# Score matmuls of a graph attention kernel in four column strips of 32 keys

## The chip, the cores and the metric

The kernel runs on one core of one Trainium2 chip. The metric is the device time in microseconds (us) of one execution. Three runs of the kernel before gave 11669.21, 11680.18 and 11687.5 us, so the median is 11680.18 us. The profiled execution that all rows below come from has a span of 11670.5 us.

## The reference

The input is x (3327 x 128), a dense adjacency matrix adj (3327 x 3327) and the weights Wq, Wk, Wv (1024 x 128 each) and Wo. The core of the computation:

```python
h = jnp.maximum(_layernorm(x), 0.0)
q = (h @ Wq.T).reshape(d, n, heads)      # d = 128, n = 3327, heads = 8
k = (h @ Wk.T).reshape(d, n, heads)
v = (h @ Wv.T).reshape(d, n, heads)
a = jnp.einsum('dnh,dmh->dnm', q, k) * d ** -0.5
a = jax.nn.softmax(a + adj + adj, axis=2)
out = jnp.einsum('dnm,dmh->dnh', a, v).reshape(n, heads * d)
return x + out @ Wo.T
```

There are 128 attention problems (one for each d), each over 3327 queries and 3327 keys with 8 numbers a row. The same bias, twice adj, is added in all of them.

## The kernel before

`prepare` computes q, k and v. It stores q and k as three bf16 pieces each, so that products of pieces add up to fp32 precision in one contraction of 75 rows (`KR`). `attend` does the attention, and `project` the last matmul and the addition. Nearly all of the time is in `attend`.

The queries are cut in 4 parts (`PARTS`) of 834 (`W`), and for each part the transposed bias, 26 tiles (`NT`) of 128 keys x 834 queries in fp32, stays on chip. Inside a part a loop runs over the 128 problems, two in one pass (`pair`, `b`). One problem in one part is called a batch here; there are 4 x 128 = 512 batches, of 26 key tiles each.

For one key tile `t` the engines do this:

- TensorE (`score`, line 677) makes the 128 x 834 scores in PSUM with two matmuls (`SEGS`), of 512 and of 322 queries. The stationary operand is 75 rows x 128 keys in bf16, loaded ahead of each of the two.
- For three tiles of four (kind "d"), VectorE adds the bias to the scores and writes them to SBUF (line 749); ScalarE then takes the exponential of three such tiles at once (line 800, 2502 elements a partition).
- For each fourth tile (kind "g"), ScalarE takes the exponential straight from PSUM (line 806) and GpSimd multiplies it with the exponential of the bias (line 829).
- TensorE (`weigh`, line 696) multiplies the exponentials with the values, which have 9 columns (8 and a column of ones). The 834 queries are cut in `CH` = 4 pieces of 208 or 209, each of which goes to a column strip of its own of the array (`tile_position=(0, 32 * c)`) and to PSUM partitions 32c to 32c+8 of one bank. The operands are fp32, and each of the four calls is two matmul instructions with a weight load each, so there are 8 pairs for a tile.

Scores have three PSUM slots of two banks (`SLOTS`). The scores of a tile wait until the tile before in the same slot, three tiles ago, was read: by VectorE (`biased`, line 673) or by ScalarE (`exped`, line 675). TensorE's program is written out by hand in steps of two tiles: the scores of tiles s+9 and s+10 (`AHEAD` = 9), then the values of two tiles of which the exponentials are done. Before each wait whose value is held in a register, TensorE's sequencer runs one register operation (lines 673, 675, 689, 692). Once in a batch, ScalarE copies the sums out of PSUM (line 789). A second path, for inputs whose scores are not bounded, is in the program too and is not run on these inputs.

The step's order in the code is this:

```python
for s in range(0, len(steps), 2):
    for nxt in (s + AHEAD, s + AHEAD + 1):
        score(...)
    for b, k in steps[s:s + 2]:
        weigh(pair, b, k)
```

Of the kernel before, what the change touches and what calls it, by code (L numbers as in the profile page):

```python
# [9 lines left out]
P = 128  # L10
# [7 lines left out]
RT = (W + P - 1) // P  # L18
RLAST = W - (RT - 1) * P
CH = 4  # L20
CHS = [W * c // CH for c in range(CH + 1)]
CHW = max(CHS[c + 1] - CHS[c] for c in range(CH))
VC = H + 1
# [504 lines left out]
def attention_programs(nc, sem, path, adj, qk_d, shift_d, v_d, o_d, bias, nat, keys, queries, values, xd, xg,  # L528
# [53 lines left out]
    def sync(sp):  # L582
# [10 lines left out]
        def attend_part(part, last=False):  # L593
# [13 lines left out]
            def store(pair, b):  # L607
                d = pair * 2 + b
                sp.wait_ge(acc_free[b], part * HALF + pair + 2)
                for c in range(CH):  # L610
                    w = CHS[c + 1] - CHS[c]
                    sp.dma_start(o_d[:, bass.ds(d * N + part * STEP + CHS[c], w)],
                                 attended[b][32 * c:32 * c + VC, 0:w]).then_inc(out_stored[b], 16)
# [22 lines left out]
        for b in range(2):  # L636
            sp.wait_ge(out_stored[b], 16 * CH * HALF * PARTS + START)

    def tensor(pe):
        with pe.Fori(0, PARTS) as part:  # L640

            pe.wait_ge(biased, part * (nd * D) + START)
            for b in range(2):
                pe.wait_ge(acc_free[b], part * HALF + 1)
            for j in range(RT):
                rows = rows_of[j]
                tile = part * RT + j
                if path.factored:
                    pe.wait_ge(nat_exp, tile + 1)
                pe.wait_ge(nat_ready, tile + 1)  # L650
                for k, (t0, n) in enumerate(GROUPS):

                    pe.wait_ge(copied, tile * NG + k + 1)
                    for t in range(t0, t0 + n):
                        cols = min(P, N - t * P)
                        last = nc.tensor.transpose(group_bank(k)[0:cols, P * (t - t0):P * (t - t0) + rows],  # L656
                                                   nat[j % 4][0:rows, t * P:t * P + cols], ident[0:rows, 0:rows])
                    last.then_inc(turned, 1)
            if not path.factored:
                find_maxima_tensor(pe, part)  # L660

            pe.wait_ge(copied, (part + 1) * (NG * RT) + NG)

            def score(pair, b, t, first=False):
                before = (part * D + pair * 2 + b)
                if t == 0:
                    pe.wait_ge(qk_loaded[b], (part * HALF + pair + 1) * (16 * BATCH_DMAS))

                holder, batches = path.slot_holder(t)
                batches = before - batches  # L670
                if not (first and t < SLOTS):
                    if path.kind[holder] == "d":
                        pe.wait_ge(biased, batches * nd + path.before(holder, "d") + 1 + START)
                    else:
                        pe.wait_ge(exped, batches * ne + path.exped_with(holder))
                for a, w in SEGS:
                    last = nc.tensor.matmul(scores[:, path.slot(t), a:a + w], keys[b][:, t * P:(t + 1) * P],  # L677
                                            queries[b][:, a:a + w], start=True, stop=True)
                last.then_inc(scored, 1)

            def weigh(pair, b, k):
                before = (part * D + pair * 2 + b)
                t = path.order[k]
                if k == 0:
                    pe.wait_ge(v_loaded[b], (part * HALF + pair + 1) * 16)

                    pe.wait_ge(acc_free[b], part * HALF + pair + 1)
                if path.kind[t] == "d":
                    pe.wait_ge(exped, before * ne + path.exped_with(t))
                    e = xd[:, path.buffer(b, t), :]  # L690
                else:
                    pe.wait_ge(factored, before * ng + path.before(t, "g") + 1 + START)
                    e = xg[:, path.buffer(b, t), :]
                for c in range(CH):
                    w = CHS[c + 1] - CHS[c]
                    last = nc.tensor.matmul(acc[32 * c:32 * c + VC, b, 0:w], values[b][:, t * VC:(t + 1) * VC],  # L696
                                            e[:, CHS[c]:CHS[c + 1]], start=(k == 0), stop=(k == NT - 1),
                                            tile_position=(0, 32 * c))
                last.then_inc(weighed, 1)

            AHEAD = path.ahead
            steps = [(b, t) for b in range(2) for t in range(NT)]
            for t in range(AHEAD):
                score(0, 0, t, first=True)
            with pe.Fori(0, HALF - 1) as pair:
                for s in range(0, len(steps), 2):

                    for nxt in (s + AHEAD, s + AHEAD + 1):
                        if nxt < len(steps):
                            score(pair, *steps[nxt])  # L710
                        else:
                            score(pair + 1, *steps[nxt - len(steps)])
# [4 lines that stand above are left out]
                    if nxt < len(steps):  # L717
                        score(HALF - 1, *steps[nxt])
                for b, k in steps[s:s + 2]:
                    weigh(HALF - 1, b, k)  # L720
# [31 lines left out]
    def group_bank(k):  # L752
        return banks[:, k, :] if k < 6 else acc[:, k - 6, :]
# [10 lines left out]
    def scalar(act):  # L764
# [5 lines left out]
        with act.Fori(0, PARTS) as part:  # L770
# [14 lines left out]
            def take(pair, b):  # L785

                act.wait_ge(weighed, (part * D + pair * 2 + b + 1) * NT + CREDIT)
                act.wait_ge(out_stored[b], (part * HALF + pair) * (16 * CH) + START)
                nc.scalar.copy(attended[b][0:96 + VC, :], acc[0:96 + VC, b, 0:CHW]).then_inc(acc_free[b], 1)  # L789
# [68 lines left out]
    def find_maxima_tensor(pe, part):  # L858
        with pe.Fori(0, D) as d:
            seen = part * D + d  # L860

            pe.wait_ge(copied, (part + 1) * (NG * RT) + NG)
            pe.wait_ge(m_loaded, (seen + 1) * (16 * 2 * SPLIT))

            pe.wait_ge(m_zeroed, part + 1)
            for t in range(NT):

                pe.wait_ge(m_added, seen * NT + max(t - SLOTS + 1, 0) + START)
                for a, w in SEGS:
                    last = nc.tensor.matmul(scores[:, t % SLOTS, a:a + w], keys[0][:, t * P:(t + 1) * P],  # L870
                                            queries[0][:, a:a + w], start=True, stop=True)
                last.then_inc(m_scored, 1)

            pe.wait_ge(m_run, (seen + 1) * NT + START)
            for r in range(RT):
                w = rows_of[r]
                last = nc.tensor.transpose(banks[0:w, r // 4, P * (r % 4):P * (r % 4 + 1)], run[:, r * P:r * P + w],
                                           ident[:, :])
            last.then_inc(m_turned, 1)
            pe.wait_ge(m_column, seen + 1)  # L880
            nc.tensor.transpose(acc[0:RT, 0, 0:P], cmax, ident[:, :]).then_inc(m_row, 1)
# [215 lines left out]
```

## Time and profile before

| | |
|---|---|
| median of three runs | 11680.18 us |
| span of the profiled execution | 11670.5 us |
| TensorE matmuls busy | 11323.6 us (97%), 135154 instructions |
| TensorE weight loads busy | 4566.6 us (39%), 135154 instructions |
| VectorE busy | 10517.9 us (90%) |
| ScalarE busy | 10532.2 us (90%) |
| GpSimd busy | 5865.1 us (50%) |
| mean DMA traffic | 46 GB/s |

Busy time of an engine is the union of its instructions, as the profiler places them. A matmul's record reaches from its start to a modelled end after the last column has left the array, so the records of matmuls that stream one after the other overlap, and the busy share of TensorE does not say how much of the time it streams. The starts of the records do.

### The profile page before, as it was taken

The page shows a single profiled execution, that of the slowest core. Times are in us where ns is not written, and L with a number is a line of the kernel's source. Part 1 is how long each engine was busy: PE and PEld are TensorE (multiplying, and loading weights), DVE is VectorE, ACT ScalarE, POOL GpSimd, SP SyncE. Part 2 cuts the span into 40 slices and gives each one's busy share as a digit, 9 for nine tenths or more (in the row PEclk, how much of TensorE's full clock was granted, in tenths as well). Part 3 has the DMA queues.
Part 4 walks back from the last instruction along what each step waited for, and adds up shares of the span by engine and source line. Part 5 has one row for each costly group of instructions (what it writes and reads, how often), then busy time and mean ns, then how long its engine had stood idle before and what let it go on. Part 6 is the DMA issues. An engine that isn't in the chain of part 4 may idle for free. (4 is left out here: it accounts for less than half of the span.)

```text
span 11670.5 us, 371828 instructions
## 1 busy us (share of the span) xinstructions
PE 11323.6 (97%) x135154; PEld 4566.6 (39%) x135154; DVE 10517.9 (90%) x10586; ACT 10532.2 (90%) x7639; POOL 5865.1 (50%) x3135
## 2 busy tenths in 40 slices
PE   5799999999899999999989999999998999999998
PEld 3333333333333333333333333333333333333334
DVE  7799999999899999999989999999998999999997
ACT  5799999999899999999979999999998999999996
POOL 4355555555355555555535555555554555555553
PEclk9899999999999999999999999999999999999999
DMA  8211111111211111111121111111111111111112
GB/s 268 73 36 34 36 35 35 36 35 35 67 34 36 35 35 36 34 36 36 34 66 34 36 35 35 36 35 35 36 51 50 34 36 36 34 36 36 34 36 85
DMA packets 326818, 531.75 MB, mean 46 GB/s; under 512 B 40015, under 2 KB 282198, under 8 KB 319958
## 3 DMA queue, kind: packets, MB, share of 16 engines
q1 hardware_dynamic: 326750, 530.76, 13.8%
q8 instruction: 53, 0.87, 0.0%
q14 instruction: 15, 0.12, 0.0%
HBM read 437.70 MB, written 92.91 MB: 45 GB/s over the span
## 5 line engine op out<-in xcount | busy, mean ns | idle before, releaser
L749 DVE TENSOR_TENSOR arena<-scores,arena 128x834 f32<-128x834 f32 x10240 | 10052.3, 1022 | 929.6 <-PE scores L677 733.7
L829 POOL TENSOR_TENSOR arena<-arena 128x834 f32<-128x834 f32 x3072 | 5747.5, 1871 | 5532.4 <-ACT arena L806 5532.4
L800 ACT ACTIVATE arena<-arena 128x2502 f32<-128x2502 f32 (+1 forms) x3584 | 7780.3, 2185 | 0.0
L696 PE MATMUL acc<-arena,values 128*9 128x208 f32 (+1 forms) x106496 | 5961.4, 341 | 1.6 <-ACT arena L800 1.6
L677 PE MATMUL scores<-queries,keys 75*128 75x512 bf16 (+1 forms) x26624 | 5918.9, 343 | 6.1 <-ACT arena L762 5.5
L696 PEld LDWEIGHTS acc<-arena,values 128*9 128x9 f32 x106496 | 2281.2, 89 | 3165.1 <-issue 1592.3
L677 PEld LDWEIGHTS scores<-queries,keys 75*128 75x128 bf16 x26624 | 2019.7, 98 | 3508.6 <-issue 1449.1
L806 ACT ACTIVATE arena<-scores 128x834 f32<-128x834 f32 x3072 | 2663.9, 867 | 737.8 <-PE scores L677 737.3
L656 PE MATMUL scores<-ident,nat 128*128 128x128 f32 x384 | 59.9, 326 | 181.3 <-ACT arena L760 93.6
L233 POOL TENSOR_TENSOR arena<-nat,arena 128x1024 bf16<-128x1024 f32 x52 | 110.7, 2130 | 144.3 <-ACT arena L315 144.3
L789 ACT COPY attended_sb<-acc 105x209 f32<-105x209 f32 x512 | 168.0, 328 | 5.8 <-PE acc L696 5.8
L269 PE MATMUL scores<-arena 128*128 128x512 f32 x208 | 103.9, 624 | 34.6 <-DVE nat L374 34.0
L731 DVE TENSOR_REDUCE small<-nat 128x1 f32<-128x3327 f32 x16 | 57.8, 3613 | 85.9 <-DMA nat<-in_adj 85.9
L656 PEld LDWEIGHTS scores<-ident,nat 128*128 128x128 f32 x384 | 53.9, 170 | 187.2 <-ACT arena L760 96.0
L776 ACT ACTIVATE nat<-nat 128x768 f32<-128x768 f32 x16 | 13.5, 843 | 121.3 <-DVE nat L734 121.3
L315 ACT CAST arena<-nat 128x1024 bf16<-128x1024 f32 x52 | 54.5, 1048 | 55.0 <-DVE nat L374 54.9
L379 DVE TENSOR_REDUCE arena<-nat 128x128 f32<-128x1024 f32 x52 | 100.3, 1928 | 0.0
L1045 ACT COPY arena<-scores 128x1024 f32<-128x1024 f32 x26 | 26.3, 1013 | 69.9 <-PE scores L1012 69.9
L760 ACT COPY arena<-scores 128x512 f32<-128x512 f32 (+1 forms) x168 | 79.4, 579 | 0.0
L275 PE MATMUL scores<-arena 128*128 128x128 f32 x416 | 53.2, 281 | 23.3 <-DVE arena L383 23.3
L374 DVE SCALAR_TENSOR_TENSOR nat<-scores,arena 128x1024 f32<-128x1024 f32 x52 | 63.4, 1218 | 9.4 <-ACT nat L312 9.4
L656 PE MATMUL scores<-ident,arena 128*128 128x128 f32 (+1 forms) x288 | 42.1, 308 | 29.0 <-ACT arena L760 28.7
(79 smaller groups left out, 748.8 us busy)
## 6 DMA issues: line engine op xcount, KB each, us to landing
keys<-qk_pieces SPq DMA_DIRECT2D x1536, 156.0 KB
queries<-qk_pieces SPq DMA_DIRECT2D x1536, 39.1 KB
values<-values SPq DMA_DIRECT2D x512, 117.0 KB, 4.9
qk_pieces<-arena SPq DMA_DIRECT2D x13, 3072.0 KB, 15.0
values<-arena SPq DMA_DIRECT2D x26, 1152.0 KB, 7.1
nat<-in_adj SPq DMA_DIRECT2D x16, 1663.5 KB, 17.1
attended<-attended_sb SPq DMA_DIRECT2D x1024, 7.3 KB
attended<-attended_sb SPq DMA_DIRECT2D x1024, 7.3 KB
```

The source lines that it names most:

```text
L233: nc.gpsimd.tensor_tensor(pieces[b][:, 2, m, :, a, :], by_feature(rest[2 * a + m]), pieces[b][:, 1, m, :, a, :], ALU.subtract).then_inc(th ...
L269: last = nc.tensor.matmul(banks[:, 2 * m + s, :], h_t[a], w_t[m][:, 4 * s:4 * s + 4, :].rearrange("p h g -> p (h g)"), start=True, stop=True)
L379: nc.vector.reduce_sum(norm[b][:, m, a, :], square[m].rearrange("p (h g) -> p g h", g=P), axis=AX.X).then_inc(normed[m], 1)
L656: last = nc.tensor.transpose(group_bank(k)[0:cols, P * (t - t0):P * (t - t0) + rows], nat[j % 4][0:rows, t * P:t * P + cols], ident[0:rows ...
L677: last = nc.tensor.matmul(scores[:, path.slot(t), a:a + w], keys[b][:, t * P:(t + 1) * P], queries[b][:, a:a + w], start=True, stop=True)
L696: last = nc.tensor.matmul(acc[32 * c:32 * c + VC, b, 0:w], values[b][:, t * VC:(t + 1) * VC], e[:, CHS[c]:CHS[c + 1]], start=(k == 0), sto ...
L749: nc.vector.tensor_tensor(xd[:, path.buffer(b, t), :], scores[:, path.slot(t), 0:W], bias[:, t, :], ALU.add).then_inc(biased, 1)
L760: return copy(bias[:, t0:t0 + n, j * P:j * P + rows], bank[:, 0:n, 0:rows])
L789: nc.scalar.copy(attended[b][0:96 + VC, :], acc[0:96 + VC, b, 0:CHW]).then_inc(acc_free[b], 1)
L800: nc.scalar.activation(e, e, ACT.Exp).then_inc(exped, 1)
L806: nc.scalar.activation(xg[:, first, :], scores[:, path.slot(t), 0:W], ACT.Exp).then_inc(exped, 1)
L829: nc.gpsimd.tensor_tensor(e[:, :], e[:, :], bias[:, t, :], ALU.mult).then_inc(factored, 1)
```

## The change

Each of the two score matmuls of a tile is made as four matmuls. The matmul of strip `c` has as its stationary operand 32 of the tile's 128 keys, sits in the array's columns 32c to 32c+31, and writes PSUM partitions 32c to 32c+31 of the same slot. All four have the same queries as moving operand. The order of strips is inside that of segments. Waits, the semaphore on the last matmul and everything else stay as they were.

```diff
@@ -18,6 +18,7 @@
 CH = 4
+QR = P // CH
 CHS = [W * c // CH for c in range(CH + 1)]
@@ -674,8 +675,11 @@
                 for a, w in SEGS:
-                    last = nc.tensor.matmul(scores[:, path.slot(t), a:a + w], keys[b][:, t * P:(t + 1) * P],
-                                            queries[b][:, a:a + w], start=True, stop=True)
+                    for c in range(CH):
+                        last = nc.tensor.matmul(scores[QR * c:QR * (c + 1), path.slot(t), a:a + w],
+                                                keys[b][:, t * P + QR * c:t * P + QR * (c + 1)],
+                                                queries[b][:, a:a + w], start=True, stop=True,
+                                                tile_position=(0, QR * c))
                 last.then_inc(scored, 1)
```

## Rows read from the trace of the kernel before

**Rows 1.** Stages: start:end, length, busy us (instructions) by engine, granted clock, DMA share, GB/s.

```profile
0.00:390.00 390.00, 195.15 (x864) 116.42 (x864) 289.06 (x228) 190.15 (x252) 117.67 (x63) 0.85 0.73 240
390.00:3126.00 2736.00, 2735.52 (x33218) 1072.82 (x33216) 2511.82 (x2560) 2555.41 (x1791) 1436.82 (x768) 1.00 0.11 36
3126.00:3345.00 219.00, 182.16 (x1992) 85.27 (x1996) 175.41 (x154) 167.99 (x163) 78.04 (x42) 0.90 0.20 63
```

**Rows 2.** The same view, a steady stretch of 1400 us inside the first part.

```profile
1200.00:2600.00 1400.00, 1400.00 (x17039) 549.55 (x17028) 1286.15 (x1311) 1308.60 (x917) 735.24 (x393) 1.00 0.10 35
```

**Rows 3.** Who waited for whom in that stretch: total us, times, longest us.

```profile
POOL arena L829 <- ACT arena L806: 665.5, 393, 3.0
...
PEld scores L677 <- DVE arena L749: 114.3, 327, 0.4
ACT arena L806 <- PE scores L677: 91.6, 328, 0.5
PEld acc L696 <- ACT arena L800: 89.6, 260, 0.3
DVE arena L749 <- PE scores L677: 89.0, 393, 0.3
```

**Rows 4.** Matmuls in order of time: start, length of the merged run, line, count.

```profile
2001.18 0.88 PE L677 MATMUL scores<-queries,keys 75*128 75x512 bf16 x4
2001.99 0.90 PE L696 MATMUL acc<-arena,values 128*9 128x208 f32 x16
2002.82 0.88 PE L677 MATMUL scores<-queries,keys 75*128 75x512 bf16 x4
```

**Rows 5.** The same, cut short after one, two and three score matmuls and four value matmuls.

```profile
2001.18 0.39 PE L677 MATMUL scores<-queries,keys 75*128 75x512 bf16 x1
2001.18 0.53 PE L677 MATMUL scores<-queries,keys 75*128 75x512 bf16 x2
2001.18 0.74 PE L677 MATMUL scores<-queries,keys 75*128 75x512 bf16 x3
2001.99 0.36 PE L696 MATMUL acc<-arena,values 128*9 128x208 f32 x4
```

**Rows 6.** Groups of that stretch by form: count, busy us, mean ns of one.

```profile
L749 DVE TENSOR_TENSOR arena<-scores,arena 128x834 f32<-128x834 f32 x1311 | 1286.9, 1022 | 114.0 <-PE scores L677 89.0
...
L829 POOL TENSOR_TENSOR arena<-arena 128x834 f32<-128x834 f32 x393 | 735.2, 1871 | 665.5 <-ACT arena L806 665.5
...
L677 PEld LDWEIGHTS scores<-queries,keys 75*128 75x128 bf16 x3408 | 258.1, 97 | 446.5 <-issue 185.2 <-DVE arena L749 114.3 <-ACT arena L806 23.3
L800 ACT ACTIVATE arena<-arena 128x1668 f32<-128x1668 f32 x66 | 104.5, 1584 | 0.0
```

**Rows 7.** ScalarE in order of time, somewhat more than one batch.

```profile
2005.10 0.87 ACT L806 ACTIVATE arena<-scores 128x834 f32<-128x834 f32 x1 [0.23 <-PE scores L677]
2005.86 0.33 ACT L789 COPY attended_sb<-acc 105x209 f32<-105x209 f32 x1
2006.08 2.31 ACT L800 ACTIVATE arena<-arena 128x2502 f32<-128x2502 f32 x1
2008.37 0.87 ACT L806 ACTIVATE arena<-scores 128x834 f32<-128x834 f32 x1
2009.13 2.28 ACT L800 ACTIVATE arena<-arena 128x2502 f32<-128x2502 f32 x1
2011.64 0.87 ACT L806 ACTIVATE arena<-scores 128x834 f32<-128x834 f32 x1 [0.23 <-PE scores L677]
2012.40 3.77 ACT L800 ACTIVATE arena<-arena 128x2502 f32<-128x2502 f32 x2
2016.65 0.87 ACT L806 ACTIVATE arena<-scores 128x834 f32<-128x834 f32 x1 [0.48 <-PE scores L677]
```

**Rows 8.** VectorE in order of time.

```profile
2000.20 2.93 DVE L749 TENSOR_TENSOR arena<-scores,arena 128x834 f32<-128x834 f32 x3 [0.26 <-PE scores L677]
2013.29 4.76 DVE L749 TENSOR_TENSOR arena<-scores,arena 128x834 f32<-128x834 f32 x5 [0.26 <-PE scores L677]
```

**Rows 9.** Value matmuls alone, at a part's end, where no scores are left (columns of Rows 1).

```profile
5931.70:5934.15 2.45, 2.41 (x56) 1.37 (x56) 2.45 (x1) 1.47 (x1) 0.00 (x0) 1.00 0.00 0
```

**Rows 10.** Register operations of TensorE's sequencer in the 1400 us: line, count, ns min/median/max.

```profile
L673 PEldq ALU_OP  x1179: 32/32/36, 1201.4 to 2598.9; - x197
L673 PEldq FUSED_REGOPS  x99: 42/51/125, 1200.6 to 2592.2; - x99
L675 PEldq ALU_OP  x293: 32/32/32, 1211.4 to 2597.4; - x147
L675 PEldq FUSED_REGOPS  x99: 37/37/42, 1205.0 to 2594.2; - x99
L689 PEldq ALU_OP  x459: 32/32/36, 1202.3 to 2599.7; - x153
L692 PEldq ALU_OP  x328: 32/32/32, 1200.9 to 2596.4; - x164
```

## The prediction

> **What bounds the kernel now.** I read the stages first. The attention loop of the first part fills the stretch from 390 to 3126 us; it is 128 batches, so one takes 2736 / 128 = 21.375 us, and 4 x 2736 = 10944 of the span's 11670.5 us are spent like this [rows 1]. The change touches nothing outside it. In a steady stretch of 1400 us the clock is fully granted (1.00, the level of 2.4 GHz), the DMA engines are a tenth busy, VectorE is busy for 1286.15 us (92%), ScalarE for 1308.60 (93%), GpSimd for half [rows 2]. These don't say who leads; the waits do. ScalarE waits 91.6 us for the scores, which is all of its idle time (1400 - 1308.6), and VectorE waits 89.0 us for the same; GpSimd waits for ScalarE and holds nobody [rows 3]. So TensorE is late for both. The waits shown for the weight loads (PEld) are not TensorE's own: a load is early or late beside matmuls that stream.
>
> The order of time shows where its time goes. Scores of two tiles start at 2001.18, values of two tiles at 2001.99, the next scores at 2002.82: one step is 1.64 us, 13 of them a batch (21.3) [rows 4]. Inside the values, four matmuls end 0.36 us and sixteen 0.90 us after the start, so a group of four strips takes (0.90 - 0.36) / 3 = 0.18 us and the four groups 0.72 us [rows 4, 5]. The four strips of one group start as one: they stream together. Inside the scores, the ends lie at 0.39, 0.53, 0.74 and 0.88 us; one tile is therefore 0.21 + 0.14 = 0.35 us, two are 0.70 us [rows 4, 5]. That is 834 columns at 2.4 GHz, 0.3475 us: full streaming. 0.72 + 0.70 = 1.42 us of 1.64 are streamed. The other 0.22 us go where the kind of matmul changes: 0.81 - 0.70 = 0.11 from scores to values, 0.83 - 0.72 = 0.11 back [rows 4]. They lie in each step, whichever engine had just finished, so they aren't waits for data.
>
> **The change part by part.** *Streaming.* Scores in four strips stream 512 and 322 columns in each strip. If the strips run together, as those of the values do, it is 0.35 us a tile as before: cost nothing. From the other side, one after the other, it would be 4 x 0.35 = 1.40 us. The value strips are the nearest row: same array columns, fp32, 208 columns in 0.18 us, where one bf16 pass at one column a cycle would be 0.087 us. They take two cycles for each 4-byte column, so four bf16 strips would need the same bytes a cycle. I take 0.35.
>
> *The switch.* After the change all matmuls of the loop are in the strip form, and the 2 x 0.11 us of a step should go, between nothing and 0.22 us. The score and value matmuls differ in two more things, the type (bf16, fp32) and the rows (75, 128), and no stretch of the trace has one change without the other. I take all of the 0.22, since the gap is the same both ways. The Trainium skill, page "TensorEngine Tiling (Array Packing)", section "Tiling Modes", says that a change of tiling mode drains TensorE while a change of tile does not; the 0.11 us at each change of kind agree.
>
> *Weight loads.* Two loads of 128 columns for a tile become eight of 32 columns. Now they are hidden: scores follow each other at the pace of their columns though each has a load of 97 ns [rows 5, 6], and eight loads for a value tile are hidden behind 0.36 us too. I cost them at nothing; the cover is the preceding group's streaming (0.21 or 0.14 us). With that cover gone, each of four groups in a step would show one load, 4 x 0.097 = 0.39 us. The same page (section "Restrictions and Gotchas") says that column tiling rules out the fast weight load, which speaks against the change; no row here shows the price of a slower load.
>
> *Instructions.* A batch now has 26 x (8 + 2) = 260 matmuls and as many loads, 520 instructions. After, it has 26 x (8 + 8) x 2 = 832. What the sequencer needs for one is bounded above by 21.375 / 520 = 41 ns, and much better by the end of a part, where value matmuls run alone: 112 instructions recorded in 2.41 us, 21.5 ns each, still at the pace of the columns [rows 9]. Below, it could be anything. I take 21.5 ns, the row with the same form of instruction: 832 x 0.0215 = 17.9 us. Register operations: 2457 in 65.5 batches, 37.5 a batch at 32 ns or little more, 1.3 us; I allow 0.3 us for the loop's own [rows 10]. Sum 19.5 us a batch for the sequencer, and 13 x 1.42 = 18.5 us for the array. So TensorE falls from 21.4 to 19.5 us at most.
>
> *What is late next.* ScalarE: busy for 1308.6 / 1400 x 21.375 = 19.98 us a batch [rows 2]. Its operations in a row follow at 0.76 us (834 elements: 2008.37 to 2009.13) and 2.29 us (2502 elements, then scores: 2006.08 to 2008.37), with hardly a gap left; only the waits of 0.23 and 0.48 us can go [rows 7]. Were all of them spaced as closely as the two in a run of 3.77 us ((3.77 - 1.58) = 2.19, with 1.58 for the shorter, of 1668 elements), the batch would be 6 x (0.76 + 2.19), 1.58 - 0.10 for the shorter one, and 6.08 - 5.86 = 0.22 for the copy, 19.4 us [rows 6, 7]; that is the lower end. VectorE: three in 2.93 us, five in 4.76 us, at 1.02 each that leaves 0.94 to 0.955 us apart, 20 of them 18.7 to 19.1 us [rows 6, 8]. GpSimd has 6 x 1.87 = 11.2 us [rows 6]. Nothing is moved past SP's queue, and the added instructions carry no wait. But a sequencer that stands at the wait of a score has 16 more instructions of that score and 32 of the values behind it, and with 19.5, 20.0 and 19.1 us three engines lie close together over only three PSUM slots, so not all of the waiting of 21.375 - 19.98 = 1.39 us goes. I keep a fifth of it: 20.25 us a batch.
>
> **The sum.** (21.375 - 20.25) x 512 = 576 us. On the profiled execution 11670.5 - 576 = 11094.5 us; the median of the runs is 9.7 us above it: **11104 us**, 4.9% less. With ScalarE's lower end (19.4) it is 1.975 x 512 = 1011 us less, 10669. With half of the waiting kept (20.7), 11335.
>
> **Rivals.** (1) *The switch isn't one of tiling* but of type or rows. The 0.22 us stay, the step stays 1.64 us, the sequencer (19.5) hides below 21.4, and the time is 11680 us, no change. For it: the trace can't separate them. Against: nothing but the symmetry of the two gaps.
>
> (2) *The sequencer becomes the bound* (the slower side). Place: the dispatch of 832 instructions a batch instead of 520. It decides from the price at which 832 p + 1.6 us exceed 21.375, that is p = 23.8 ns, a tenth over my 21.5. At 25 ns: 22.4 us, +525 us, 12205 us. At the far end of 41 ns: 35.7 us, 19000 us. At 22.5 to 23.7 ns it would be 20.3 to 21.3 us, some gain left, 11140 to 11640 us. Against it: the 21.5 ns is already held down by the array's columns in that row, so the true price may be lower. For it: the row lasts 2.4 us only, with part of it perhaps dispatched ahead. The Trainium skill, "TensorE: Matmul & The Clock Gate", Part 1, gives about 62 ns for a matmul where its decoding is left to firmware; by it 416 matmuls would take 25.8 us and the time would be 13900 us, but 56 matmuls in 2.41 us are 43 ns each with their loads, so this trace contradicts it for this chip's setting.
>
> (3) *The loads show.* With the 0.39 us above, a step is 1.42 + 0.39 = 1.81 us, a batch 23.5, and the time 12780 us; it turns slower once more than 0.22 us of the 0.39 show. Against: hidden loads everywhere in the loop now.
>
> (4) *The strips of one moving operand run one after the other.* A step is 2.8 + 0.72 us, a batch 45.8, the time 24200 us. Against: the value strips.
>
> **Chances.** My forecast with its neighbourhood (10850 to 11350): 0.52. Below 10850: 0.05. A gain partly eaten by the sequencer or by coupling over the slots (11350 to 11657): 0.15. Rival 1, within 0.2% (about what a measurement of this kernel can tell from no change): 0.08. Slower by more than 0.2%: 0.20, of it 0.11 the sequencer, 0.07 the loads, 0.02 serial strips; a quarter of this below 11850 us. Faster then has 0.72. The range 10850 to 11850 leaves out 0.05 below and 0.14 above.
>
> **What would show it.** Right: steps of value and score groups follow without the 0.11 us; score records come in fours with one start; ScalarE's waits for the scores shrink from 91.6 us in 1400 to a fifth or a third; 26 tiles take some 20.2 us. Rival 1: the gap stays at a change of kind. Rival 2: score groups start more than 0.21 and 0.14 us apart, with the four starts of a group spread out, and all engines less busy than now. Rival 3: a group's first matmul starts after its load, by 0.1 us. Wrong in size: VectorE, not ScalarE, the one without idle time, or waits for the scores unchanged while the gap is gone.

## The result and the profile after

The changed kernel takes 10791.98 us (median of four runs, 10790.11 to 10792.65) against 11683.84 us of the kernel before (median of four): ratio 0.9236, 95% interval 0.9223 to 0.9249. It is 7.6% faster where 4.9% were forecast, and lies 58 us below the low end of the range.

First the steady stretch of 1400 us of the kernel after, by stages (columns as in [rows 1]):

```profile
1200.00:2600.00 1400.00, 1359.62 (x29652) 738.37 (x29648) 1349.65 (x1426) 1387.97 (x998) 804.55 (x428) 1.00 0.11 38
```

1426 additions of VectorE are 71.3 batches of 20, so a batch takes 19.635 us where it took 21.375 [rows 1]. 1.74 x 512 = 891 us: the whole gain is in the loop. ScalarE went from 93% busy to 99% and VectorE from 92% to 96% [rows 2].

The matmuls and loads of the kernel after in order of time (start, length of the merged run):

```profile
2001.31 0.60 PEld L700 LDWEIGHTS acc<-arena,values 128*9 128x9 f32 x16
...
2001.44 0.89 PE L700 MATMUL acc<-arena,values 128*9 128x208 f32 x16
2001.97 0.29 PEld L679 LDWEIGHTS scores<-queries,keys 75*32 75x32 bf16 x8
2002.14 0.89 PE L679 MATMUL scores<-queries,keys 75*32 75x512 bf16 x16
...
2002.85 0.89 PE L700 MATMUL acc<-arena,values 128*9 128x208 f32 x16
...
2003.56 0.54 PE L679 MATMUL scores<-queries,keys 75*32 75x512 bf16 x8
```

Values at 2001.44, scores at 2002.14, values at 2002.85, scores at 2003.56: 0.70 to 0.71 us each, which is the streaming alone. Before, the same stages were 0.81 and 0.83 us apart [rows 4]. The 0.11 us at each change of kind are gone, in both directions. The loads of the next kind now start while the kind before still streams (the scores' at 2001.97, 0.17 us ahead of their matmul). In the kernel before, a kind's first load started with its first matmul:

```profile
2006.90 0.47 PEld L696 LDWEIGHTS acc<-arena,values 128*9 128x9 f32 x16 [0.34 <-issue]
2006.90 0.90 PE L696 MATMUL acc<-arena,values 128*9 128x208 f32 x16
```

Who waited for whom in the 1400 us of the kernel after:

```profile
POOL arena L833 <- ACT arena L810: 597.5, 428, 2.4
PEld scores L679 <- DVE arena L753: 116.2, 393, 0.7
PEld scores L679 <- ACT arena L810: 81.8, 213, 0.6
PEld acc L700 <- ACT arena L804: 73.2, 213, 0.5
DVE arena L753 <- PE scores L679: 50.4, 142, 0.5
PE scores L679 <- DVE arena L753: 17.8, 71, 0.3
PE scores L679 <- ACT arena L810: 15.0, 71, 0.2
ACT arena L804 <- DVE arena L753: 12.2, 72, 0.2
```

The order is turned round. ScalarE's 91.6 us of waiting for the scores [rows 3] are not in the list any more; it has 12.2 us left, for VectorE. TensorE, whose matmul records had no gap in this stretch before [rows 2], now stands still for VectorE and ScalarE at the PSUM slots. ScalarE in order of time shows it without gaps:

```profile
2008.24 2.28 ACT L804 ACTIVATE arena<-arena 128x2502 f32<-128x2502 f32 x1
2010.42 0.85 ACT L810 ACTIVATE arena<-scores 128x834 f32<-128x834 f32 x1
2011.16 2.29 ACT L804 ACTIVATE arena<-arena 128x2502 f32<-128x2502 f32 x1
2013.35 0.86 ACT L810 ACTIVATE arena<-scores 128x834 f32<-128x834 f32 x1
```

From the long exponential to the next one over scores it is now 2.18 and 2.19 us, not the 2.29 that I read in the kernel before [rows 7]. This is where the forecast went wrong, and the section behind the experiments comes back to it.

### The profile page after: what moved, and what is told of

It reads as the page before. It is cut to its first block and busy times, and to the rows that moved or that the text cites. A ratio compares the mean times of both kernels' runs of the same rounds, so it can differ in the third digit from the quotient of the medians.

```text
span 10790.6 us, 531572 instructions
## 1 busy us (share of the span) xinstructions
PE 10149.3 (94%) x215026; PEld 5575.0 (52%) x215026; DVE 10165.1 (94%) x10586; ACT 10279.0 (95%) x7639; POOL 5895.4 (55%) x3135
## 3 DMA queue, kind: packets, MB, share of 16 engines
q8 instruction: 70, 1.15, 0.0%
## 5 line engine op out<-in xcount | busy, mean ns | idle before, releaser
L753 DVE TENSOR_TENSOR arena<-scores,arena 128x834 f32<-128x834 f32 x10240 | 9699.6, 1019 | 399.9 <-PE scores L679 398.8
L679 PE MATMUL scores<-queries,keys 75*32 75x512 bf16 (+1 forms) x106496 | 6071.0, 341 | 240.9 <-DVE arena L753 127.3
L700 PE MATMUL acc<-arena,values 128*9 128x208 f32 (+1 forms) x106496 | 6044.2, 339 | 57.8 <-ACT arena L804 2.3
L679 PEld LDWEIGHTS scores<-queries,keys 75*32 75x32 bf16 x106496 | 2592.8, 95 | 2638.2 <-DVE arena L753 844.1
L700 PEld LDWEIGHTS acc<-arena,values 128*9 128x9 f32 x106496 | 2718.4, 90 | 2143.3 <-ACT arena L804 529.6
L1049 ACT COPY arena<-scores 128x1024 f32<-128x1024 f32 x26 | 26.3, 1012 | 71.3 <-PE scores L1016 71.3
L270 PEld LDWEIGHTS scores<-arena 128*128 128x128 f32 x208 | 36.4, 194 | 86.7 <-issue 86.6
```

What stands on the lines that cost most here:

```text
L270: last = nc.tensor.matmul(banks[:, 2 * m + s, :], h_t[a], w_t[m][:, 4 * s:4 * s + 4, :].rearrange("p h g -> p (h g)"), start=True, stop=True)
L679: last = nc.tensor.matmul(scores[QR * c:QR * (c + 1), path.slot(t), a:a + w], keys[b][:, t * P + QR * c:t * P + QR * (c + 1)], queries[b][ ...
L753: nc.vector.tensor_tensor(xd[:, path.buffer(b, t), :], scores[:, path.slot(t), 0:W], bias[:, t, :], ALU.add).then_inc(biased, 1)
```

## The experiments

All are compared with runs of the kernel before on the same chip; batch times are from the steady stretch of 1200 to 2600 us, by the count of VectorE's additions or of the exponentials over scores.

**Is it the change of tiling?** Theory A: each change between the full array and strips, or between strips of two widths, costs 0.11 us. The first run alternates more often in the kernel before:

```diff
-                for s in range(0, len(steps), 2):
-                    for nxt in (s + AHEAD, s + AHEAD + 1):
+                for s in range(0, len(steps), 1):
+                    for nxt in (s + AHEAD,):
...
-                    for b, k in steps[s:s + 2]:
+                    for b, k in steps[s:s + 1]:
```

> The kernel before, with TensorE's steps made of one tile in place of two (scores of one tile, values of one tile), so that the kind of matmul changes twice as often for the same matmuls. Theory A (each change between full-array scores and strip values costs 0.11 us, 0.22 us a step): 26 instead of 13 steps a batch, +2.86 us a batch of 21.375, +1464 us over 512 batches, about 13150 us. Rival B (the 0.22 us are waits for ScalarE or VectorE that happen to lie at the change): the waits stay what they are over a batch, within 1% of 11680 us.

Measured: 22344.81 us, ratio 1.914 (1.910 to 1.917). Neither theory had this. The reason is in the stages and the order of time of this kernel:

```profile
390.00:1000.00 610.00, 609.88 (x3736) 97.56 (x3738) 298.29 (x292) 293.40 (x204) 164.07 (x88) 0.50 0.05 17
1200.00:2600.00 1400.00, 1400.00 (x8610) 223.18 (x8602) 679.54 (x662) 665.62 (x464) 370.80 (x199) 0.50 0.05 18
```

```profile
2000.94 0.88 PE L677 MATMUL scores<-queries,keys 75*128 75x512 bf16 x2
2001.74 0.89 PE L696 MATMUL acc<-arena,values 128*9 128x208 f32 x8
2002.56 0.88 PE L677 MATMUL scores<-queries,keys 75*128 75x512 bf16 x2
```

The granted clock is 0.50, the level of 1.2 GHz, from the first batch to the last, though matmul records cover all of the time. What TensorE did in it is the alternation after each tile. At half the clock one tile's scores and values stream for 2 x 0.35 + 2 x 0.36 = 1.42 us, and the step of one tile takes 1.62 us (2000.94 to 2002.56). The 0.20 us left for two changes are nearly the 0.22 us of a step of two tiles at the full clock. ScalarE and VectorE are idle for half of the time here, so nobody makes TensorE wait, and the 0.20 us come once a tile instead of once in two tiles. Rival B falls: the cost goes with the changes. That it would take only 1464 us was wrong, since the clock fell as well; at the full clock that number was not tested. The price of a change is about the same in us at both levels of the clock.

The same edit in the changed kernel:

> The changed kernel with the same steps of one tile. Theory A (the cost is the change of tiling mode, and with both kinds in the strip form there is none): within 1.5% of 10792 us. Rival B (the cost belongs to the change of type or rows, which is still there, and is only hidden in the changed kernel): it comes into sight with 26 steps, over 11500 us.

Measured: 10767.11 us, ratio 0.9221 (0.9205 to 0.9236), 25 us below the changed kernel, clock 1.00. There are twice as many changes of type (bf16 to fp32) and of rows (75 to 128). The time alone could hide a small price, since TensorE isn't the bound of this kernel any more (below); its starts show that there is none:

```profile
2001.26 0.53 PE L700 MATMUL acc<-arena,values 128*9 128x208 f32 x8
2001.61 0.53 PE L679 MATMUL scores<-queries,keys 75*32 75x512 bf16 x8
2001.97 0.53 PE L700 MATMUL acc<-arena,values 128*9 128x208 f32 x8
2002.32 0.53 PE L679 MATMUL scores<-queries,keys 75*32 75x512 bf16 x8
```

One tile's scores or values take 0.35 to 0.36 us each, half of what two tiles take without a change between them. So neither type nor rows is the cause.

Last, score strips of another width, in the changed kernel:

```diff
-QR = P // CH
+QR = P // 2
...
-                    for c in range(CH):
+                    for c in range(2):
```

> The changed kernel with two score strips of 64 keys in place of four of 32; the values stay in strips of 32 columns. Theory A (what costs is the change from one width of column strip to another): 0.22 us a step is back, about 11680 us (11600 to 11800). Rival C (only a change between the full array and any strips costs): as the changed kernel or a little below, 10700 to 10800 us, since it has 26 x 8 fewer instructions a batch.

Measured: 11780.01 us, ratio 1.0088 (1.0071 to 1.0105). Its scores and values in order of time:

```profile
1999.87 0.90 PE L679 MATMUL scores<-queries,keys 75*64 75x512 bf16 x8
2000.70 0.90 PE L700 MATMUL acc<-arena,values 128*9 128x208 f32 x16
2001.52 0.90 PE L679 MATMUL scores<-queries,keys 75*64 75x512 bf16 x8
```

0.83 and 0.82 us: the cost is back with strips on both sides, because they are of two widths. The gain of the changed kernel hangs on the two kinds having the same strip width. Theory A is shown, rivals B and C are out. The Trainium skill, page "TensorEngine Tiling (Array Packing)", section "Tiling Modes", states that the change of mode drains the engine and a change of tile doesn't. These three runs agree that the change of mode is what costs. That it is a drain they don't show: the 0.11 us could as well be the next kind's first load, 97 ns long [rows 6], which starts with its matmul instead of ahead of it, and no run separates the two.

**What held the kernel before, and what holds it after?** The first run of this group takes work from ScalarE in the changed kernel (400 of 834 columns of each fourth tile's exponential are left out; `xd` and `xg` are set to zero once at the start, in this run and in the three behind it):

```diff
-                        nc.scalar.activation(xg[:, first, :], scores[:, path.slot(t), 0:W], ACT.Exp).then_inc(exped, 1)
+                        nc.scalar.activation(xg[:, first, 0:434], scores[:, path.slot(t), 0:434], ACT.Exp).then_inc(exped, 1)
```

> The changed kernel in which ScalarE's exponential of the fourth tiles leaves out 400 of 834 columns (the rest keeps old values), so that it has 400 x 0.85 ns x 6 = 2.0 us less a batch. Theory D (the changed kernel is held by ScalarE, 19.4 us of work in a batch of 19.66 us): the batch falls to what VectorE and TensorE need, 19.0 to 19.5 us, 10450 to 10710 us. Rival E (held by TensorE's sequencer or array at 19.5 to 19.7 us): unchanged, 10770 to 10810 us.

Measured: 10390.6 us, ratio 0.8899 (0.8884 to 0.8914), a batch of 18.82 us. It falls by 401 us, more than theory D allowed, as both of its other bounds were set too high. The stretch shows who is the bound now:

```profile
1200.00:2600.00 1400.00, 1385.04 (x30928) 864.54 (x30924) 1399.05 (x1488) 1356.95 (x1042) 838.77 (x447) 1.00 0.12 40
```

VectorE is busy for 1399.05 of 1400 us, at 1400 / 1488 = 0.94 us an addition. The same cut in the kernel before:

> The kernel before with the same cut of ScalarE's work as in the run with less of it: 400 of 834 columns of the exponential of the fourth tiles are left out, 2.0 us less a batch. If TensorE alone held the kernel before, the time doesn't move: 11650 to 11700 us. Rival (ScalarE at 93% busy was a part of the bound): down by up to 2.0 us a batch, 10700 us; half of it 11200 us.

Measured: 11688.46 us, ratio 1.0009 (0.9999 to 1.0018). ScalarE's busy time in the stretch fell from 1308.60 us [rows 2] to 1191.06, and nothing came of it. ScalarE was no part of the bound. VectorE's work was not cut in the kernel before; against it speaks the evenness of TensorE's steps, whose mean in that stretch is 1400 / (65.55 x 13) = 1.643 us, next to the 1.64 us of the step in [rows 4].

The next run cuts VectorE's work in the changed kernel: additions over 684 of 834 columns, the rest left out, and the exponential with a scale of 0.25.

> The changed kernel in which VectorE's additions leave out 150 of 834 columns (and the exponential has a scale of 0.25 so that old values stay finite), so that VectorE has about 150 / 0.96 = 156 ns x 20 = 3.1 us less a batch. Theory D (ScalarE is the bound at 19.4 us of 19.66): down to 19.4 at the lowest, 10660 to 10790 us. Rival F (VectorE holds it): a fall as large as with less ScalarE work, to 10400 us or below.

Measured: 10634.29 us, ratio 0.9109 (0.9094 to 0.9124), 19.30 us a batch. ScalarE is busy for all of its 1400 us:

```profile
1200.00:2600.00 1400.00, 1377.09 (x30160) 770.25 (x30156) 1206.16 (x1451) 1400.00 (x1016) 818.01 (x436) 1.00 0.12 39
```

So ScalarE's own work is 19.3 us a batch, and the 19.635 us of the changed kernel are this and 0.3 us of getting in each other's way, which go once VectorE has room.

> The changed kernel with both cuts together, so that TensorE is what is left. By the streams it needs 13 x 1.42 = 18.5 us a batch, 10200 us; if the sequencer's 832 instructions and register operations take more (at 20.5 ns 17.1 + 1.6 = 18.7 us) 10300 us; if they were 19.5 us, as predicted, 10700 us.

Measured: 10259.23 us, ratio 0.8786 (0.8771 to 0.8800), 18.57 us a batch. That is what was reckoned for the streams; the sequencer isn't seen at all. From one stage of values to the next it is 1.41 us in this run:

```profile
2000.72 0.88 PE L702 MATMUL acc<-arena,values 128*9 128x208 f32 x16
2001.43 0.88 PE L681 MATMUL scores<-queries,keys 75*32 75x512 bf16 x16
2002.13 0.89 PE L702 MATMUL acc<-arena,values 128*9 128x208 f32 x16
```

So the streams proper are 13 x 1.41 = 18.3 us, and 0.2 us are over. What the three engines need in the changed kernel is then 19.3 (ScalarE), 18.8 (VectorE) and at most 18.6 us (TensorE).

**What does an added matmul instruction cost?** The same columns, in more pieces:

```diff
+SEGS4 = [(0, 256), (256, 256), (512, 161), (673, 161)]
...
-                for a, w in SEGS:
+                for a, w in SEGS4:
```

> The changed kernel with the scores of a tile cut in four pieces of queries (256, 256, 161, 161) in place of two (512, 322), each in four strips: the same columns streamed, 1248 matmuls and loads a batch in place of 832. If the sequencer's price for one is 20 ns, a batch takes 1248 x 0.020 + 1.6 = 26.6 us, 14350 us; if it is 14 ns or less the time stays within 1% of 10792 us. The loads are rival: four loads of a group of strips, if 0.10 us isn't hidden by 161 columns (0.067 us), add 2 x 0.03 us a tile, 1.7 us a batch, 11670 us.

Measured: 12534.38 us, ratio 1.0735 (1.0718 to 1.0753), between the two numbers of the sequencer. But it isn't the price of an instruction. The jump at the end of the loop, in the sequencer's register operations of this kernel (line 710) and of the changed one (line 709), and the queue of instruction fetches of both:

```profile
L710 PEldq COMPARE_BRANCH  x30: 3328/3608/3932, 1223.1 to 2559.4; - x30
```

```profile
L709 PEldq COMPARE_BRANCH  x36: 215/215/215, 1221.4 to 2596.9; - x36
```

```profile
q8 instruction: 3074, 50.36, 1.7%
```

```profile
q8 instruction: 70, 1.15, 0.0%
```

The jump back takes 3.6 us in place of 0.2, once in two batches, and 50 MB of instructions are fetched in place of 1.15 MB: the loop of 2496 matmuls and loads is fetched anew in each pass, the one of 1664 is not. A stage away from the jump, and the 10 us behind one:

```profile
1238.40:1262.40 24.00, 23.92 (x757) 19.97 (x755) 23.08 (x25) 23.52 (x17) 14.12 (x8) 1.00 0.11 36
1268.40:1278.40 10.00, 6.78 (x124) 4.73 (x120) 3.98 (x5) 4.71 (x4) 2.86 (x2) 0.66 0.21 69
```

Away from it ScalarE is 98% busy, and the starts of VectorE's additions show what a pass loses. From the 12th to the 40th addition behind the jump it takes 27.73 us in the changed kernel and 27.91 us here (means over the passes of the 1400 us); the first twelve take 11.6 and 18.2 us. So nearly all of the loss lies close behind the jump, and 416 more instructions a batch cost next to nothing away from it. 1512 instructions in 24 us are 15.9 ns each, so the price is at most that. Behind the jump the granted clock is 0.66. The extra 1742 us are 6.8 us for each of 256 passes, 3.4 of them the jump; the other half is the time at the lower clock and of getting going again, which I did not separate. Three pieces put the loop between the two:

> The changed kernel with the scores of a tile cut in three pieces of queries (256, 256, 322), each in four strips: 1040 matmuls and loads a batch in place of 832, and a loop of 2080 of them in place of 1664 (2496 in the run with four pieces, where the jump back takes 3.6 us in place of 0.2). Theory G (dispatch of an instruction costs under 10 ns, and only the jump of a loop that is too long shows): if this loop is still short enough, the time is within 0.5% of 10792 us; if it is too long, the jump adds 3.4 us in two batches, 870 us, and some more by the clock. Rival H (each added instruction costs): between 10792 and 12534 us, by its share of the added instructions a third of the way, 11370 us, with the jump at 0.2 us.

Measured: 11831.4 us, ratio 1.0128 (1.0113 to 1.0144). Its jump:

```profile
L710 PEldq COMPARE_BRANCH  x32: 3300/3564/3891, 1219.3 to 2567.0; - x32
```

1039 us more than the changed kernel, or 4.1 us a pass, of which 3.35 are the jump. From the 12th to the 40th addition it takes 27.74 us, what the changed kernel takes, so rival H is out. Theory G holds for the jump; that an instruction costs under 10 ns is not shown, only the 15.9 ns above. The edge lies between 1664 and 2080 matmuls and loads in a loop (the loop's register operations come on top). The change itself went from 1040 to 1664 and stayed on the right side of it.

**Can fewer changes do without strips?** Steps of four tiles in the kernel before (`range(0, len(steps), 4)`, with four scores and then four tiles of values):

> The kernel before, with TensorE's steps made of four tiles in place of two, so that the kind of matmul changes half as often. Theory A (0.11 us a change, TensorE the bound): 6.5 pairs of changes less a batch, -1.4 us, 21.375 to 20.0 us, 10950 us. Against it stands a new wait: four tiles' scores in a row over three PSUM slots, where the fourth waits for the first to be read (about 1 us), with TensorE's queue empty behind it; if that wait shows in each step it costs 6.5 x 0.5 us or more a batch and the time is 12600 us or above.

Measured: 12925.67 us, ratio 1.1064 (1.1047 to 1.1081). The second case of the expectation: TensorE stands at the PSUM slots inside each step, as its order of time shows.

```profile
1999.96 0.53 PE L677 MATMUL scores<-queries,keys 75*128 75x512 bf16 x2 [0.33 <-ACT arena L806]
2000.41 1.60 PE L696 MATMUL acc<-arena,values 128*9 128x208 f32 x32
2001.95 1.23 PE L677 MATMUL scores<-queries,keys 75*128 75x512 bf16 x6
2003.51 0.53 PE L677 MATMUL scores<-queries,keys 75*128 75x512 bf16 x2 [0.33 <-ACT arena L806]
```

A step of four tiles takes 3.55 us in place of 2 x 1.64. Of the two ways tried to save the changes, only the same strip width does it without a new wait. Theory A's own number for fewer changes (10950 us) stays untested, since the wait hides it.

**A version that beats both.** ScalarE is the bound, so its copy of the sums out of PSUM goes to VectorE, in its order behind tile 14, with steps of one tile (the last two lines are ScalarE's):

```diff
+            def take(pair, b):
+
+                dve.wait_ge(weighed, (part * D + pair * 2 + b + 1) * NT + CREDIT)
+                dve.wait_ge(out_stored[b], (part * HALF + pair) * (16 * CH) + START)
+                nc.vector.tensor_copy(attended[b][0:96 + VC, :], acc[0:96 + VC, b, 0:CHW]).then_inc(acc_free[b], 1)
...
-                    if n == 7 and previous is not None:
-                        take(*previous)
```

> The changed kernel with steps of one tile, and with the copy of the sums out of PSUM made by VectorE (after its additions to tile 14) in place of ScalarE. ScalarE loses 0.21 us a batch (19.4 to 19.2), VectorE gains some 0.3 us (18.8 to 19.1). Theory D (ScalarE is the bound of the changed kernel): from 10767 us down by up to 0.2 x 512 = 100 us, to 10670 us. Rival (the two are so close that VectorE's added work is late in turn): no gain, 10760 to 10850 us.

Measured: 10623.32 us, ratio 0.9094 (0.9081 to 0.9106), 1.6% below the changed kernel. The 144 us against the run with one-tile steps are 0.28 us a batch, more than the copy's 0.21. Both engines are then equally full:

```profile
1200.00:2600.00 1400.00, 1385.98 (x30144) 737.46 (x30140) 1390.94 (x1522) 1390.88 (x943) 818.48 (x435) 1.00 0.12 39
```

> The changed kernel with steps of one tile and the scores made ten tiles ahead of the values in place of nine. Theory D (ScalarE at 19.4 us is the bound and only 0.2 us of waiting are left in a batch of 19.6): 10680 to 10790 us, little or nothing. If the waits left are for TensorE's place in its order: towards 10680 us.

Measured: 10764.18 us, ratio 0.9213 (0.9201 to 0.9226), 3 us below the same kernel with nine tiles, which is nothing clear of noise. More tiles ahead had nothing to give; less work for ScalarE had.

## Why the prediction was wrong, step by step

- *TensorE is the bound before.* Right as far as tested: 2 us a batch less for ScalarE changed the time by a ratio of 1.0009; VectorE was not relieved.
- *The strips stream together at 0.35 us a tile, and their loads are hidden.* Right: 0.70 to 0.71 us for the scores of two tiles. The values of two tiles take the same, a little less than the 0.72 us read, so a step streams for 1.41 us and not 1.42.
- *All of the 0.22 us a step goes, and it belongs to the tiling.* Right, shown by three runs; rival 1 is out.
- *The sequencer needs 19.5 us a batch.* Wrong, without harm. The 21.5 ns [rows 9] were the pace of the array's columns, an upper bound, and I put it into the sum as the value. Rival 2 got its chance of 0.11 from it. The price is at most 15.9 ns. The Trainium skill ("TensorE: Matmul & The Clock Gate", Part 1) gives about 62 ns for a matmul where its decoding is left to firmware; this trace doesn't show that case, since 757 matmuls in 24 us are 31.7 ns each, with their loads.
- *ScalarE needs 19.98 us a batch.* This is the step that failed. I took its busy time as its need, because "hardly a gap" was left between its operations. Its need is 19.3 to 19.4 us, the value that stood in the same paragraph as the lower end.
- *A fifth of the waiting stays, 0.27 us.* Right in size, 19.635 - 19.3 = 0.3 us, and by luck: the fifth had no row behind it, and the waiting that it was a fifth of was itself too small (1.39 us, where 21.375 - 19.3 is 2.1).
- *The sum.* 20.25 us a batch were forecast and 19.635 measured; (20.25 - 19.635) x 512 = 315 us is the whole miss of 312 us. With the lower end of ScalarE and the same 0.27 us it would have been 19.67 us and 10807 us.
- *The range.* It left a chance of 0.05 to all below 10850, although the lower end of the bound, 10669, was worked out. One reading of one row decided between the two. (Of the 0.20 for a slower kernel, a quarter inside the range leaves 0.15 above it, not 0.14.)

Why busy time was more than need: in the kernel before, the exponential at 2008.37 [rows 7] seems to follow the long one at once, 0.02 us ahead of its end. The scores that it reads are the first tile of the second of these runs of the kernel before, and those of the exponential at 2005.10, which counts as having waited, are the first tile of the first run:

```profile
2004.46 0.88 PE L677 MATMUL scores<-queries,keys 75*128 75x512 bf16 x4
2007.73 0.88 PE L677 MATMUL scores<-queries,keys 75*128 75x512 bf16 x4
```

The first tile of such a run ends 0.53 us after its start [rows 5], at 2004.99 and 2008.26, and both exponentials start 0.11 us later. So both waited for TensorE. An operation of ScalarE that finds its data ready starts 0.10 us before the end of the record of the one ahead (2010.42 against 2008.24 + 2.28 in the kernel after). The wait at 2008.37 was 0.10 us long and lay in that overlap, where no view counts it as idle. It isn't the only one: all 392 exponentials over scores in the 1400 us start 0.115 us after the end of their scores, so all six of a batch waited. Five of the six count as waits (328 in 65.5 batches [rows 3]), but the first 0.10 us of each of these lies in the overlap too and counts as busy. Six times 0.10 to 0.11 us are nearly all of the 0.7 us by which 19.98 was above 19.3.

## What to carry to other kernels

Where TensorE is late and alternates between two kinds of matmul, give both the same tiling, even where one fills the array: in this kernel the full-array one in strips of the other's width streamed as fast, and the 0.11 us at each change went. Read the next bound from the closest spacing of an engine's operations, not from its busy time and not from the absence of a gap; a short wait hides where the records overlap. Before matmuls are cut smaller, look at the length of the loop, since the fetch of a loop that is too long costs more than its instructions.

## What the runs showed that I had not expected

The clock: with a change of tiling after every tile, it stayed at 0.50 for the whole loop, which nearly doubled the time (22344.81 us), while the kernel before, with the change after every second tile, ran at 1.00. Matmul records covered all of both stretches. Both kernels enter the loop at 0.50. The kernel before leaves this level in the first batch and stays at 1.00:

```profile
386.00:399.00 13.00, 11.41 (x46) 3.22 (x50) 8.69 (x9) 8.08 (x11) 3.58 (x2) 0.50 0.00 0
399.40:420.00 20.60, 20.60 (x258) 8.05 (x247) 18.69 (x20) 18.69 (x12) 11.16 (x6) 1.00 0.01 3
```

The one with a change after every tile never does inside a part. The Trainium skill ("TensorE: Matmul & The Clock Gate", Part 1) names waits between bursts of matmuls and frequent small breaks between groups of them as what costs a kernel the clock, and says of both that the clock then goes back and forth. In this trace there are no such waits, only two breaks of 0.1 us in each 1.6 us, and the clock stays down. What exactly it answers to was not tried further.

The loop: 1664 matmuls and loads jump back in 0.2 us, 2080 and 2496 in 3.6 us, with 42 and 50 MB of instructions fetched in place of 1.15.
